# Transposed copies of the contexts and of nine weight matrices, prepared at launch, in a twelve-stage Perceiver kernel

### What is the reference?

```python
# layer 1 cross attention: 16 heads of 64, float32
q = (x @ W_q).reshape(b, n, h, d).transpose(0, 2, 1, 3)
k = (context @ W_k).reshape(b, m, h, d).transpose(0, 2, 1, 3)
v = (context @ W_v).reshape(b, m, h, d).transpose(0, 2, 1, 3)
attn = softmax(einsum('bhnd,bhmd->bhnm', q, k) * d ** -0.5)
out = einsum('bhnm,bhmd->bhnd', attn, v) ... @ W_o + b_o
# layer 0 cross attention: the same form, 8 heads, with layer norms and a mask
# layer 1 feed-forward: 8 experts of width 256, two chosen per token
h12 = jnp.einsum('btd,ehd->bteh', x, w12)
hidden = jax.nn.silu(h12[..., :H]) * h12[..., H:]
expert_out = jnp.einsum('bteh,edh->bted', hidden, w3)
y = jnp.sum(total_probs[..., None] * expert_out, axis=-2)
# layer 2 cross attention: one head of 128
scores = jnp.einsum('bse,bte->bst', query @ Wq + bq, key @ Wk + bk) / inv_scale
out = jnp.einsum('bst,bte->bse', softmax(scores), value @ Wv + bv)
```

### What was edited?

The launch code adds a transposed copy (the last two axes swapped) of the contexts and of nine weight matrices as further inputs in DRAM. The layer 1 cross attention loads each batch's context transposed, and ScalarE and VectorE round and split it straight from SBUF; the context jobs disappear from TensorE's queue. Both this stage and the layer 0 one load their weights transposed, and the row maximum is transposed from a broadcast view, without the wide copy. The layer 2 cross attention loads every context twice, as rows and transposed, both double-buffered, and the copy on GpSimd is gone; 28 short matmuls whose results are not used stand in its opening on TensorE. The layer 1 feed-forward loads its weights transposed, the gate matrix element by element, and GpSimd makes hi and lo parts, as in the other two feed-forward parts. The diff, cut to its core:

```diff
-        peak, peak_wide, shift = s.sb("peak", [P, TURNS]), s.sb("peak_wide", [P, TURNS, P]), s.sb("shift", [P, BANK])
+        peak, shift = s.sb("peak", [P, TURNS]), s.sb("shift", [P, BANK])
...
-                move_context(fresh, w_ctx, 1, ctx_loaded[1])
+                sp.dma_start(fresh[:], core.w["ctx_1024_turned"][1]).then_inc(ctx_loaded[1], 16)
                 load_rows(1)
                 for b in range(BATCHES - 1):
                     if b + 2 < BATCHES:
-                        sp.wait_ge(spare_free, CHUNK_DONE[b + 1, len(CTX_CHUNKS) - 1])
-                        move_context(fresh, w_ctx, b + 2, ctx_loaded[b % 2])
+                        sp.wait_ge(ctx_split, len(CTX_CHUNKS) * (b + 1))
+                        sp.dma_start(fresh[:], core.w["ctx_1024_turned"][b + 2]).then_inc(ctx_loaded[b % 2], 16)
...
-                            turn = nc.tensor.transpose(turned_bank[:, c * P:(c + 1) * P], peak_wide[:, c, :], core.ident[:])
+                            turn = nc.tensor.transpose(turned_bank[:, c * P:(c + 1) * P], peak[:, c:c + 1].to_broadcast([P, P]), core.ident[:])
...
-                return nc.scalar.copy(keys_hi[:, b % 2, c0:c0 + n], bank[:, 0:n])
+                return nc.scalar.copy(keys_hi[:, b % 2, c0:c0 + n], fresh[:, c0:c0 + n])
...
-                return nc.vector.tensor_tensor(lo, bank[:, 0:n], hi, ALU.subtract)
+                return nc.vector.tensor_tensor(lo, fresh[:, c0:c0 + n], hi, ALU.subtract)
...
-                nc.vector.tensor_reduce(peak[:], turned_bank[:].rearrange("p (c k) -> p c k", k=P), AX, ALU.max)
-                dve.drain()
-                nc.vector.tensor_copy(peak_wide[:], over_last(peak[:], P)).then_inc(peak_ready, 1)
+                nc.vector.tensor_reduce(peak[:], turned_bank[:].rearrange("p (c k) -> p c k", k=P), AX, ALU.max).then_inc(peak_ready, 1)
...
-                sp.wait_ge(rows_ready, pair + 1)
-                opening.load_staged(sp, pair + 2, parity)
+                sp.wait_ge(score_half, 2 * pair + 2)
+                opening.load_keys(sp, pair + 2, parity)
+                sp.wait_ge(sums_done, pair + 1)
+                opening.load_rows(sp, pair + 2, parity)
...
-            def turn_context(pair, parity, jobs):
-
-                if jobs[0] == (0, 0):
-                    pe.wait_ge(staged_loaded[parity], 64 * (pair + 1))
-                for h, c in jobs:
-                    c0, n = CHUNKS[c]
-                    bank = fill("AD"[c % 2])
-                    for k in range(c0 // P, -(-(c0 + n) // P)):
-                        size = tile_of_keys[k][1]
-                        turn = nc.tensor.transpose(bank[:, k * P - c0:k * P - c0 + size], staged[0:size, parity, h, k, :],
-                                                   core.ident[0:size, 0:size])
-                    filled("AD"[c % 2], turn)
-
             def make_queries(pair):
                 filled("A", nc.tensor.matmul(fill("A")[:, 0:P], fold_qk[:], yT[:, bass.ds(pair * P, P)], start=True, stop=True))
 
-            def scores(pair, first=False):
+            def scores(pair, parity, nth, first=False):
+                pe.wait_ge(keys_loaded[parity], 16 * (nth + 1))
                 if not first:
                     pe.wait_ge(exp_done, pair)
                 for c, (c0, n) in enumerate(CHUNKS):
                     for h in range(2):
                         mm = nc.tensor.matmul(score[h * SEQ:(h + 1) * SEQ, c0:c0 + n], queries[:, h * SEQ:(h + 1) * SEQ],
-                                              keysT[:, h, c0:c0 + n], start=True, stop=True)
+                                              keysT[:, parity, h, c0:c0 + n], start=True, stop=True)
...
-                for jobs, tiles in ((ALL_CTX[0:2], range(0, 6)), (ALL_CTX[2:4], range(6, CT)), (ALL_CTX[4:], ())):
-                    if not last:
-                        turn_context(nth, 1 - parity, jobs)
-                    if not first:
-                        sum_context(pair - 1, 1 - parity, tiles, turned, first=isinstance(pair, int) and pair == 1)
+                scores(pair, parity, nth, first)
+                if not first:
+                    sum_context(pair - 1, 1 - parity, nth if parity else nth - 1, turned, first=isinstance(pair, int) and pair == 1)
                 if not last:
                     make_queries(pair + 1)
-                    keys_kept = {name: lane[name].count() for name in "AD"}
+                    asked = {name: lane[name].count() for name in "AD"}
...
-            def copy_rows(pair, parity):
-
-                if isinstance(pair, int) and pair == 0:
-                    pool.wait_ge(first_full, len(ALL_CTX))
-                elif isinstance(pair, int) and pair == 1:
-                    pool.wait_ge(act_full, ACT_FIRST + 5)
-                else:
-                    pool.wait_ge(sums_done, pair - 1)
-
-                    pool.wait_ge(act_full, ACT_FIRST + ACT_PAIR * (pair - 1) + 5)
-                for h in range(2):
-                    for part in ((slice(0, P), slice(0, CT - 1)), (slice(0, TAIL), slice(CT - 1, CT))):
-                        source = staged[part[0], parity, h, part[1], :]
-                        copy = nc.gpsimd.tensor_tensor(rows[part[0], parity, h, part[1], :], source,
-                                                       over_tiles(zeros[part[0], :], source.shape[1]), ALU.add)
-                copy.then_inc(rows_ready, 1)
...
-                w1_src, w2_src = w1.rearrange("e (c p) d -> p e c d", p=P), w2.rearrange("e d h -> d e h")
-                sp.dma_start(w1_rows[:, 0], w1_src[:, 0]).then_inc(w1_loaded[0], 16)
-                sp.dma_start(wg_rows[:], wg).then_inc(gate_loaded, 16)
-                sp.dma_start(w2_rows[:, 0], w2_src[:, 0]).then_inc(w2_loaded[0], 16)
-                sp.dma_start(w1_rows[:, 1:E], w1_src[:, 1:E]).then_inc(w1_loaded[1], 16)
-                sp.dma_start(w2_rows[:, 1:E], w2_src[:, 1:E]).then_inc(w2_loaded[1], 16)
+                w1_src, w2_src = w1.rearrange("e d h -> d e h"), w2.rearrange("e (c p) d -> p e c d", p=P)
+                sp.dma_start(w1_sb[:, 0], w1_src[:, 0]).then_inc(w1_loaded[0], 16)
+                with nc.allow_non_contiguous_dma("gate columns"):
+                    sp.dma_start(wg_sb[:], wg.rearrange("e d -> d e")).then_inc(gate_loaded, 16)
+                sp.dma_start(w1_sb[:, 1:E], w1_src[:, 1:E]).then_inc(w1_loaded[1], 16)
+                sp.dma_start(w2_sb[:, 0], w2_src[:, 0]).then_inc(w2_loaded[0], 16)
+                sp.dma_start(w2_sb[:, 1:E], w2_src[:, 1:E]).then_inc(w2_loaded[1], 16)
                 load_next(sp)
...
-            def turn_weights(e):
-
-
-                if e:
-                    pe.wait_ge(w_split, e)
-                    pe.wait_ge(w2_kept, e)
-                else:
-                    pe.wait_ge(yT_split, 2)
-                pe.wait_ge(w1_loaded[min(e, 1)], 16)
-                for c in range(WIDE // P):
-                    turn = nc.tensor.transpose(aux[0][:, c * P:(c + 1) * P], w1_rows[:, e, c, :], core.ident[:])
-                turn.then_inc(w_turned, 1)
...
+        @block.gpsimd
+        def _(pool):
+            for e in range(E):
+                if e <= 1:
+                    pool.wait_ge(w1_loaded[e], 16)
+                nc.gpsimd.tensor_copy(w1_hi[:, e], w1_sb[:, e])
+                pool.drain()
+                nc.gpsimd.tensor_tensor(w1_lo[:, e], w1_sb[:, e], w1_hi[:, e], ALU.subtract).then_inc(w_split, 1)
...
+    def load_keys(self, sp, pair, parity):
+
+        src = self.core.w["ctx_1024_turned"][bass.ds(pair * 2, 2)].rearrange("h d n -> d h n")
+        sp.dma_start(self.keysT[:, parity], src).then_inc(self.keys_loaded[parity], 16)
...
+TURNED = {"L2_xattn_Wq": "L2_xattn_Wq_turned", "L2_xattn_Wk": "L2_xattn_Wk_turned",
+          "L1_ffn_w12": "L1_ffn_w12_turned", "L1_ffn_w3": "L1_ffn_w3_turned",
+          "ctx_1024": "ctx_1024_turned", "L0_xattn_Wq": "L0_xattn_Wq_turned", "L0_xattn_Wkv": "L0_xattn_Wkv_turned",
+          "L1_xattn_W_q": "L1_xattn_W_q_turned", "L1_xattn_W_k": "L1_xattn_W_k_turned", "L1_xattn_W_v": "L1_xattn_W_v_turned"}
...
+    turned = {dst: np.swapaxes(np.asarray(inputs[src]), -1, -2) for src, dst in TURNED.items()}
+    for name, value in {**inputs, **constants(), **turned}.items():
```

More of the change, by code:

```diff
@@ L264, in column_attention_stage @@
     CHUNK_DONE = {}
-    JOBS_IN_ORDER = [jobs[n] for jobs in JOBS for n in sorted(jobs)]
+    JOBS_IN_ORDER = [jobs[n] for jobs in JOBS for n in sorted(jobs) if normed or jobs[n][0] != "context"]
     for number, job in enumerate(JOBS_IN_ORDER):
@@ L525, in late @@
                         pe.wait_ge(own_split, 2)
[L526 to L529, removed]
+                if what == "bias":
                     for h in range(NH):
@@ L629, in unit @@
                     elif job[0] == "context":
-                        filled(turn_context(job[1], job[2], fill()))
+                        if normed:
+                            filled(turn_context(job[1], job[2], fill()))
                     else:
```

(40 more changed lines are left out.)

261 lines of the change are left out of this document (77 added, 184 removed).

### What did one profiled run look like?

One profiled execution on the slowest core, in us unless ns is written; L12 is line 12 of the kernel. 1 busy time (PEld: TensorE's weight loads), 2 busy tenths in 40 slices (PEclk: granted clock), 3 DMA queues, 4 the chain that ended last, 5 costly groups with the idle time before them and its releaser, 6 DMA issues. The chain is left out here.

```text
span 2795.6 us, 44841 instructions
## 1 busy us (share of the span) xinstructions
PE 2617.1 (94%) x16865; PEld 2195.2 (79%) x16865; DVE 1780.7 (64%) x3733; ACT 1627.8 (58%) x2865; POOL 1402.9 (50%) x1111
## 2 busy tenths in 40 slices
PE   5999999898999999999988888997999999999878
PEld 4899998686999999999987766785677777777647
DVE  7888885455555555555544545527888888888572
ACT  4888886335766666666643344434666666666433
POOL 1877875111766666666720062204666756566240
PEclk9999999999999999999999999999999999999999
DMA  3333231022011111101004041202000000000000
GB/s 113 95 86 108 73 97 37 15 58 63 25 38 35 36 36 36 36 24 37 24 7 135 1 118 32 61 1 80 25 13 25 14 25 25 14 25 2 3 1 8
DMA packets 222577, 117.88 MB, mean 42 GB/s; under 512 B 21368, under 2 KB 217633, under 8 KB 222369
## 3 DMA queue, kind: packets, MB, share of 16 engines
q1 hardware_dynamic: 222368, 115.11, 15.0%
HBM read 100.39 MB, written 13.64 MB: 41 GB/s over the span
## 5 line engine op out<-in xcount | busy, mean ns | idle before, releaser
L873 POOL TENSOR_TENSOR L_xattn_held<-L_xattn_held,L_xattn_shift 128x512 f32<-128x512 f32 (+1 forms) x613 | 762.8, 1290 | 285.1 <-ACT L_xattn_shift L794 285.0
L590 PEld LDWEIGHTS L_xattn_acc<-L_xattn_rows,L_xattn_held 128*128 128x128 f32 (+2 forms) x5120 | 621.0, 192 | 34.4 <-DVE L_xattn_mixed L976 8.8
L590 PE MATMUL L_xattn_acc<-L_xattn_rows,L_xattn_held 128*128 128x129 f32 (+2 forms) x5120 | 630.4, 276 | 5.2 <-DVE L_xattn_mixed L976 5.2
L997 DVE TENSOR_TENSOR L_xattn_running<-L_xattn_ring,L_xattn_running 128x512 f32<-128x512 f32 (+1 forms) x384 | 264.2, 688 | 269.1 <-PE L_xattn_ring L572 257.3
L784 ACT ACTIVATE L_xattn_held<-L_xattn_held 128x512 f32<-128x512 f32 (+2 forms) x640 | 400.4, 631 | 0.2
L1642 POOL TENSOR_TENSOR L_xattn_projected<-L_xattn_along,L_xattn_crossed 128x512 f32<-128x512 f32 (+1 forms) x256 | 271.5, 1071 | 256.1 <-DVE L_xattn_crossed L1709 254.0
L777 ACT COPY L_xattn_held<-L_xattn_ring 128x512 f32<-128x512 f32 (+1 forms) x416 | 243.3, 585 | 227.7 <-DVE L_xattn_running L997 193.2
L570 PE MATMUL L_xattn_ring<-L_xattn_queries_hi,L_xattn_keys_hi 128*128 128x512 f32 (+2 forms) x640 | 281.3, 440 | 3.4 <-DVE L_xattn_keys_lo L901 2.0
L572 PE MATMUL L_xattn_ring<-L_xattn_queries_hi,L_xattn_keys_lo 128*128 128x512 f32 (+2 forms) x640 | 253.6, 396 | 0.0
L571 PE MATMUL L_xattn_ring<-L_xattn_queries_lo,L_xattn_keys_hi 128*128 128x512 f32 (+2 forms) x640 | 253.0, 395 | 0.0
L1346 PE MATMUL L_xattn_sums<-L_xattn_probT,L_xattn_rows 128*128 128x256 f32 (+2 forms) x896 | 242.8, 382 | 0.6 <-ACT L_xattn_mixed L1531 0.6
(11 more groups left out here) (610 smaller groups left out, 4911.2 us busy)
## 6 DMA issues: line engine op xcount, KB each, us to landing
L_xattn_raw<-in_ctx SPq DMA_DIRECT2D x16, 768.0 KB
context_normalised<-L_xattn_fresh SPq DMA_DIRECT2D x16, 768.0 KB
L_xattn_rows<-context_normalised SPq DMA_DIRECT2D x16, 768.0 KB
first_loads_fresh<-in_ctx SPq DMA_DIRECT2D x16, 768.0 KB
L_xattn_rows<-in_ctx SPq DMA_DIRECT2D x16, 768.0 KB
opening_staged<-in_ctx SPq DMA_DIRECT2D x16, 768.0 KB
L_xattn_xhat<-context_normalised SPq DMA_DIRECT2D x16, 768.0 KB
L_ffn_w<-in_L_ffn_W SPq DMA_DIRECT2D x2, 896.0 KB, 6.7
```

Source lines behind the costliest of these rows:

```text
L590: mm = nc.tensor.matmul(acc[:, c // 2, c % 2 * WIDE:(c % 2 + 1) * WIDE], held[0:n, u % 2, k, c * P:(c + 1) * P], rows[0:n, b % 2, k, :], s ...
L873: nc.gpsimd.tensor_tensor(tile, tile, shift[0:keys_of_tile[k]], ALU.subtract).then_inc(shifted, 1)
L997: seen = nc.vector.tensor_tensor(most, bank, most, ALU.max)
```

### What were the times without the change?

| | |
|---|---|
| time, median of 3 | 2806.31 us (2805.92 to 2808.92) |
| the profiled execution: its own time, its span | 2797.42 us, 2795.6 us |
| TensorE matmul busy | 2617.1 us, 94% of the span |
| VectorE busy | 1780.7 us, 64% |
| ScalarE busy | 1627.8 us, 58% |
| GpSimd busy | 1402.9 us, 50% |
| DMA | 117.88 MB, mean 42 GB/s |
| mean granted TensorE clock | 0.982 of full speed |

### What did the forecast say?

TensorE was taken to bound layer 1's long cross attention stretch, a chain per pair layer 2's. The terms 25 + 4 + 8 + 2 + 12 gave 51 us off, so 2755 us, range 2730 to 2776 us.

### Faster or slower?

| | before | after |
|---|---|---|
| time, median of 4 each | 2806.11 us (2803.92 to 2808.92) | 2765.66 us (2762.18 to 2768.67) |
| the profiled execution: its own time, its span | 2797.42 us, 2795.6 us | 2762.18 us, 2760.3 us |
| TensorE matmul busy | 2617.1 us | 2571.2 us |
| DMA | 117.88 MB | 130.94 MB |

What follows compares the result with a forecast made beforehand.

Steps and rivals of the forecast that it cites:

- Context transposes of layer 1: Layer 1 cross attention, full TensorE queue: all context transposes of the stage leave it, 25 us off.
- Opening of layer 1: Layer 1 cross attention, opening: weight transposes and their copies go, 4 us off.
- Layer 1 feed-forward: Transposes of the weights go and expert 0 starts without waiting for transpose, copy and split: 8 us off.
- Opening of layer 2: Layer 2 cross attention, opening: 2 us off.
- Loop of layer 2: Layer 2 cross attention: six pairs near 11 us each instead of 12.1, between 9.6 and 12.9; 10 us off.
- The way to a slower kernel that the forecast named: Layer 2 doubled loads at half rate, 25.8 us for six pairs each: 2849 us; slower by over 0.2%: 0.03.
- Layer 0: Layer 0 cross attention, opening: 2 us off.

### Why was the prediction right, and which of its terms were not?

The forecast was 2755 us in a range of 2730 to 2776; the change brought 2765.66, from 2806.11. It held because the main cause was the one it named: the transposes of the layer 1 contexts stood in the queue of a full TensorE, and without them this stage takes 796.0 us instead of 815.6. That is 19.6 of the 35.3 us between the two profiled executions. With the cross attentions of layers 0 and 1 changed alone the kernel took 2778.86 us against 2802.6, which is 23.7 us off. The sum, 51 us where 40.5 were measured, was wrong in most of its other terms, and that it came so near is in part luck: the stages that were changed account for 28.6 of the 35.3 us between the two profiles, and 6.8 us lie in code that was not changed.

**Context transposes of layer 1: 25 us forecast, 19.5 measured.** The mechanism was right, the size was not. The loads of contexts show the pace: before, six batches lie between the loads at 1012.22 and 1305.83 us, 48.9 us each; after, between 1000.79 and 1286.59, 47.6 us each. That is 1.30 us less for 13 transposes, 0.10 us each, and 19.5 us for 15 batches. The forecast priced one by the busy time of its group, 0.154 us (28.3 us for 184). But when matmuls overlap, a busy time, even as a union, counts the tail that the next one hides: a single one took 0.277 us on average. What one costs the queue is the distance between starts: in before four transposes start at 1148.07 and the score matmul behind them at 1148.43, 0.09 us each. The Trainium skill, "VectorE: DVE Perf Modes", "The three transpose paths", gives 390 ns for a 128x128 bf16 transpose on TensorE; here, in float32 and in a full queue, the distance between starts is a quarter of that.

**Opening of layer 1: 4 us forecast, nothing left of it in the profile of after.** The weight transposes went, and the first scores start 12.3 us after the stage's start instead of 14.4. But then TensorE ran at half of its clock from 650 to 656 us and at 0.74 until 662, where it had 1.00 before: the query products took 3.75 us instead of 2.02 and nine score matmuls 4.14 instead of 2.19. The two losses are 3.7 us. So the step was right for the work and left out the clock, which it took for given: in another run the same code was granted 0.93 and 1.00 there, and the stage took 791.5 us, 24.1 less than before, of which the 19.5 us of the context transposes leave 4.6. What makes the clock fall is not settled: three short matmuls put in to hold the clock made no difference in two comparisons.

**Layer 1 feed-forward: 8 us forecast, 2.0 measured, and no more than its spread.** With one and the same code the stage took 102.9 to 106.4 us in different runs. The transposes went, and an expert's step takes 10.1 us instead of 10.8. What was overlooked is the new work on GpSimd: it splits the weights of the experts almost without a pause from 1480.9 to 1494.8 us, while VectorE chooses the experts in a dozen small operations. Those with two inputs from SBUF were held until the running GpSimd instruction ended, 0.47 to 1.07 us instead of 0.23, and the choice took 7.3 us instead of 3.5, with TensorE waiting 5.70 us behind it. With GpSimd held back until the choice is over, and nothing else changed, the operations took 0.23 us again and the stage 98.2 us (98.2 to 99.7 in the five runs with this edit). So 6.7 of the 8 us were there to be had, and the placement of the GpSimd work gave up 4.7 of them. The Trainium skill, "GPSIMD Engine Reference", "1. Specifications", says that GpSimd's interfaces to SBUF are shared with VectorE, and names instructions with two SBUF inputs as one of the cases of contention. The traces agree: 1.07 us for two inputs, 0.22 for one.

**Opening of layer 2: 2 us off forecast, 6.0 us added.** This step was wrong in sign. The change put 28 matmuls there whose results are not used; the forecast did not price them. The first 24 hold TensorE for 12.29 us, 7.1 us longer than the latents that it waits for. Without the 28 the opening took 8.5 us instead of 15.7, 1.2 less than the 9.7 of before, so what the change took out of the opening was worth 1.2 of the 2 us. The loop behind it did not become longer (95.2 us, 95.6), though the granted clock was 0.57 in the opening and 0.80 in the 15 us behind it, and the first scores took 4.33 us instead of 2.92.

**Loop of layer 2: 10 us forecast, 11.7 measured, for another reason.** The forecast saw two bounds for a pair, a chain of 9.6 us without the transposes and 12.9 us for its loads at 254 GB/s, and settled at 11 because of the loads. The chain was the bound, 9.4 to 9.8 us a pair, and the loads only just kept up: the 254 GB/s of the forecast were too low, and in stretches of 10 us the DMA engines moved 320 to 340 GB/s, about 9.9 us for the 3.28 MB of a pair. With the chain any shorter, or with more pairs, the loads would be the bound; the last two pairs already wait 0.90 and 0.31 us. With all but 128 of 1601 columns of the transposed contexts left unloaded, the loop was only 0.6 us shorter than with one other change: the ten small weight loads, whose issue took 6.7 us between two context loads, put behind the last context. That alone took the loop from 95.6 to 89.3 us. So the wait for DMA that there was, 4.95 us in one pair with a clock of 0.80 behind it, came of the order on the issuing queue: with the same bytes and another order it was gone. The way to a slower kernel that the forecast named, loads at half the rate, would have shown as long waits for the context at every pair, and there was one of note.

**Layer 0: 2 us forecast for the opening, none there.** The first load of a batch's own rows comes at 60.63 us, after 60.08 before. The 1.3 us of the stage come from the two batches behind it, where the granted clock was 0.93 instead of 0.87 from 60 to 86 us. Whether the wide copy, which VectorE no longer makes, has a part in that is not shown: with the copy put back the stretch of all batches took 395.8 us, after 393.6, but a run without the copy took 395.8 us too.

The three faults mended together, that is the unused matmuls out, GpSimd held back and the small loads last, gave 2747.78 us (ratio to before 0.9812, 0.9787 to 0.9836) and 2747.24 us (0.9797) in two comparisons. By these ratios it is 12 and 16 us faster than the change as made (0.9855); the three stages account for 17.0 us between the profiles.

### What carries over to other kernels?

Price work taken off a full TensorE queue by the distance between starts, not by busy time. When work moves to an idle engine, ask what that engine shares: here GpSimd, idle in this stage before, doubled a stretch of VectorE that was on the critical path, and one wait gave it back. Judge an edit of a few us by its stage in several profiles: here a stage of unchanged code moved by 3 to 5 us with the granted clock. Before a transfer is held to be bound by bandwidth, look at what its queue was issuing just before, and then at how full the DMA engines are. And see when matmuls that only keep the clock up come to an end: here they outlasted the awaited operand by 7 us and gave back 1.4.

### What did the runs show of the hardware that was not expected?

- In the layer 1 feed-forward VectorE's operations with two SBUF inputs did not share time with a GpSimd elementwise instruction that was under way; they ended behind it. Each of the three long ones above ended 0.07 to 0.08 us behind it, whether the GpSimd instruction took 0.61 or 1.29 us. A reduction with one input was not touched (0.22 us). At 1484.85 us VectorE was first by 0.02 us: its operation took 0.23 us, and the cast 0.68 instead of 0.61.
- A transpose whose 128 columns are one column read 128 times (the broadcast view) cost no more than one from a written copy: a batch of layer 1 took 47.6 us with the copy and without.
- Issuing a small load took the sync engine 0.6 us, and 6.7 us for ten in a row, while a load of 1601 KB was issued in 0.40 us and landed in 7.6. The small loads were dear by their number.
- The granted clock in the first 20 us of the layer 1 stage differed between kernels that are alike up to there (0.50 or 0.93 in 650 to 656 us), and with it the stage by 4 us. One profile of each kernel does not tell such a difference from an effect; the same stage in runs that leave it alone does.
